# Graph-attention kernel: the setup reordered around the query and key weights, and the first batch's stacks copied head by head

### What does this kernel compute?

```python
q, k, v = (proj(Wq, bq), proj(Wk, bk), proj(Wv, bv))          # x @ W.T + b, by heads
scores = einsum('bhqd,bhkd->bhqk', q, k) / sqrt(32)
attn = softmax(where(adj + eye > 0, scores, -inf))
h = x + (attn @ v) @ Wo.T + bo
x1 = (h - mean) * rsqrt(var + 1e-5) * gamma + beta
feat = x1 @ fc_w.T + fc_b
logits = feat @ q_w.T + q_b + (feat @ k_w.T + k_b).T
m = logits + (1 - adj) * -1e9
out = softmax(where(m >= 0, m, 0.01 * m)) @ feat + x1
```

### Which lines change?

The DMA queue starts with the query and key weights, x and the four columns of query and key bias, each group on its own semaphore; adjacency, the other weights and the constants follow. TensorE, ScalarE and VectorE prepare only the query and key weights at first, then go into the list of steps, and do the setup of the other weights (`other_weights`) between the first batch's projections of group 0 and those of group 1. Setup uses the banks of the scores, of the output and one of the turned tiles, and no more the two shared ones that the projections take. The copies of the first batch's group 0 are 24 DMAs instead of six, four heads after one another with a semaphore for each head, and a head's first score tile waits for that head only.

```diff
@@ -51,6 +51,7 @@
 FIRST, LAST = -1, NB + 1
@@ -237,14 +238,22 @@
         weights_loaded, cols_loaded, const_loaded = sem("weights_loaded"), sem("cols_loaded"), sem("const_loaded")
-        N_WEIGHTS, N_COLS, N_CONST = 6, 3, 12
+        qk_loaded, bias_loaded = sem("qk_loaded"), sem("bias_loaded")
+        N_QK, N_BIAS, N_WEIGHTS, N_COLS, N_CONST = 2, 4, 4, 3, 8
         ident_made = sem("ident_made")
+        setup_banks = [*sm_bank, o_bank, et_bank[1]]
         setup_pe, setup_act, setup_dve = sem("setup_pe"), sem("setup_act"), sem("setup_dve")
 
+
+        def stack_count(g, b):
+
+
+            return stacked[g].of(f"stack{g}", b) - (6 * 16 if g == 0 and b >= 0 else 0)
 
@@ -266,22 +275,27 @@
         @block.sync
         def _(sp):
 
-            for k, w in enumerate((wq, wk, wv, wo)):
+            def load_weight(k, w, signal):
                 sp.dma_start(z[:, k, 0:N].rearrange("p (o i) -> p o i", o=DT),
-                             w.rearrange("(o p) i -> p o i", p=P)).then_inc(weights_loaded, 16)
+                             w.rearrange("(o p) i -> p o i", p=P)).then_inc(signal, 16)
+
+            load_weight(WQ, wq, qk_loaded)
+            load_weight(WK, wk, qk_loaded)
+            sp.dma_start(x_in[:, :, :], rows(x, 0)).then_inc(x_loaded.sem, 16)
+            for k, b in enumerate((bq, bk)):
+                for g in range(NG):
+                    sp.dma_start(bias_col[:, k, g:g + 1], b[g * P:(g + 1) * P].rearrange("(i d) -> d i", i=GH),
+                                 allow_slow_non_contiguous=True).then_inc(bias_loaded, 16)
+            sp.dma_start(adj_in[:, :, :], rows(adj, 0)).then_inc(adj_loaded.sem, 16)
+            load_weight(WV, wv, weights_loaded)
+            load_weight(WO, wo, weights_loaded)
             sp.dma_start(h[0][:, 0:DT, :], fc_w.rearrange("(o p) i -> p o i", p=P)).then_inc(weights_loaded, 16)
             sp.dma_start(kw_col[:, :], k_w.rearrange("a (g p) -> p (a g)", p=P),
                          allow_slow_non_contiguous=True).then_inc(weights_loaded, 16)
-            sp.dma_start(x_in[:, :, :], rows(x, 0)).then_inc(x_loaded.sem, 16)
 
             for col, b in ((bias_col[:, 2, :], bv), (gamma_col[:, :], gamma), (beta_col[:, :], beta)):
                 sp.dma_start(col, b.rearrange("(g p) -> p g", p=P),
                              allow_slow_non_contiguous=True).then_inc(cols_loaded, 16)
-            for k, b in enumerate((bq, bk)):
-                for g in range(NG):
-                    sp.dma_start(bias_col[:, k, g:g + 1], b[g * P:(g + 1) * P].rearrange("(i d) -> d i", i=GH),
-                                 allow_slow_non_contiguous=True).then_inc(const_loaded, 16)
-            sp.dma_start(adj_in[:, :, :], rows(adj, 0)).then_inc(adj_loaded.sem, 16)
             for row, b in ((gamma_row, gamma), (rest_row, beta), (bo_row, bo), (fcb_row, fc_b)):
                 sp.dma_start(row[:, :], b.partition_broadcast(P)).then_inc(const_loaded, 16)
             for row, b in ((qw_row[:, :], q_w), (scratch[:, 2, 0:D], k_w)):
@@ -293,7 +307,16 @@
                 sp.wait_ge(dve_done.sem, max(dve_done.of(f"q_lo{g}", b), dve_done.of(f"k_lo{g}", b)))
                 sp.wait_ge(sm_done.sem, sm_done.of((g + 1) * TILES // 2 - 1, b - 1))
-                for part, (q_part, k_part) in enumerate(((qt_hi, kt_hi), (qt_lo, kt_hi), (qt_hi, kt_lo))):
+                parts = ((qt_hi, kt_hi), (qt_lo, kt_hi), (qt_hi, kt_lo))
+                if g == 0 and b == 0:
+                    for i in range(GH):
+                        for part, (q_part, k_part) in enumerate(parts):
+                            to = slice(DH * part, DH * (part + 1))
+                            for stack_to, src in ((q_stack, q_part), (k_stack, k_part)):
+                                sp.dma_start(f(stack_to[g][to, i, :]), f(src[g][i:P:GH, :]))\
+                                    .then_inc(first_stack[i], 16)
+                    return
+                for part, (q_part, k_part) in enumerate(parts):
                     to = slice(DH * part, DH * (part + 1))
                     sp.dma_start(f(q_stack[g][to, :, :]), f(q_part[g][:, :])).then_inc(stacked[g].sem, 16)
                     sp.dma_start(f(k_stack[g][to, :, :]), f(k_part[g][:, :])).then_inc(stacked[g].sem, 16)
@@ -306,6 +329,8 @@
             def iteration(t):
                 for s in range(TILES):
+                    if t == 0 and s == 0:
+                        sp.wait_ge(setup_pe, 7)
...
-            sp.wait_ge(setup_pe, 7)
@@ -339,32 +363,40 @@
             pe.wait_ge(ident_made, 2)
-            pe.wait_ge(weights_loaded, 16 * N_WEIGHTS)
-            setup_banks = [*shared, *sm_bank][:5] + [o_bank]
-            for k in range(5):
+
+            def turn_weight(k):
...
                                                    src, ident[:, :])
                 last.then_inc(setup_pe, 1)
-            pe.wait_ge(setup_dve, 1)
...
-            pe.wait_ge(setup_dve, 9)
+
+            pe.wait_ge(qk_loaded, 16 * N_QK)
+            turn_weight(WQ)
+            turn_weight(WK)
+
+            def other_weights():
+                pe.wait_ge(weights_loaded, 16 * N_WEIGHTS)
+                pe.wait_ge(ident_made, 4)
+                for k in (WV, WO, FC):
+                    turn_weight(k)
+                pe.wait_ge(setup_dve, 4)
+                for i in range(DT):
+                    for o in range(DT):
...
+                last.then_inc(setup_pe, 1)
+                pe.wait_ge(setup_act, 5)
+                pe.wait_ge(setup_dve, 7)
...
+                last.then_inc(setup_pe, 1)
@@ -487,8 +519,11 @@
             def scores(s, b):
                 g, i, qt = tile(s)
-                if s % (TILES // NG) == 0:
-                    pe.wait_ge(stacked[g].sem, stacked[g].of(f"stack{g}", b))
+                if g == 0 and b == 0:
+                    if qt == 0:
+                        pe.wait_ge(first_stack[i], 6 * 16)
+                elif s % (TILES // NG) == 0:
+                    pe.wait_ge(stacked[g].sem, stack_count(g, b))
@@ -506,6 +541,13 @@
                 for s in range(TILES):
+                    if t == FIRST and s == FIRST_QK:
+                        pe.wait_ge(setup_dve, 3)
+                    if t == FIRST and s == AFTER_QK:
+                        other_weights()
+                    if t == 0 and s == 0:
+                        pe.wait_ge(setup_act, 7)
+                        pe.wait_ge(setup_dve, 10)
@@ -574,31 +616,37 @@
         def _(act):
-            banks = [*shared, *sm_bank]
-            for k in range(4):
+
+            def high_parts(k):
                 act.wait_ge(setup_pe, k + 1)
...
-            act.wait_ge(const_loaded, 16 * N_CONST)
-            act.wait_ge(setup_dve, 9)
+
+            high_parts(WQ)
+            high_parts(WK)
+            act.wait_ge(setup_dve, 3)
+
+            def other_weights():
+                high_parts(WV)
+                high_parts(WO)
+                act.wait_ge(setup_pe, 5)
+                nc.scalar.copy(scratch[:, 6, :], setup_banks[FC][:, :]).then_inc(setup_act, 1)
...
+                last.then_inc(setup_act, 1)
@@ -644,7 +692,11 @@
-                act.wait_ge(stacked[g].sem, stacked[g].of(f"stack{g}", b - 1))
+                if g == 0 and b == 1:
+                    for i in range(GH):
+                        act.wait_ge(first_stack[i], 6 * 16)
+                else:
+                    act.wait_ge(stacked[g].sem, stack_count(g, b - 1))
                 nc.scalar.activation(dst[g][:, :], bank_of[f"{name}{g}"][:, :], ACT.Identity,
                                      bias=bias_col[:, k, g:g + 1]).then_inc(act_done.sem, 1)
@@ -753,19 +807,8 @@
         def _(dve):
-            dve.wait_ge(weights_loaded, 16 * N_WEIGHTS)
-            dve.wait_ge(ident_made, 4)
-            for o in range(DT):
-                last = nc.vector.tensor_scalar(scratch[:, 0, o * P:(o + 1) * P], scratch[:, 1, 0:P], kw_col[:, o:o + 1], None, ALU.add)
...
+
+            def low_parts(k):
                 dve.wait_ge(setup_act, k + 1)
...
-            dve.wait_ge(const_loaded, 16 * N_CONST)
-            nc.vector.tensor_scalar(bias_col[:, 0, :], bias_col[:, 0, :], -SCALE, None, ALU.mult)
+            low_parts(WQ)
+            low_parts(WK)
+            dve.wait_ge(bias_loaded, 16 * N_BIAS)
+            nc.vector.tensor_scalar(bias_col[:, 0, :], bias_col[:, 0, :], -SCALE, None, ALU.mult)\
+                .then_inc(setup_dve, 1)
+
+            def other_weights():
+                dve.wait_ge(weights_loaded, 16 * N_WEIGHTS)
+                dve.wait_ge(ident_made, 4)
...
+                last.then_inc(setup_dve, 1)
+                dve.wait_ge(cols_loaded, 16 * N_COLS)
...
+                last.then_inc(setup_dve, 1)
+                low_parts(WV)
+                low_parts(WO)
+                dve.wait_ge(setup_act, 6)
...
+
+                dve.wait_ge(const_loaded, 16 * N_CONST)
+                dve.wait_ge(setup_pe, 7)
```

(107 more changed lines are left out.)

### What did one profiled run look like?

One profiled execution on the slowest core, in us unless ns is written; L12 is line 12 of the kernel. 1 busy time (PEld: TensorE's weight loads), 2 busy tenths in 40 slices (PEclk: granted clock), 3 DMA queues, 4 the chain that ended last, 5 costly groups with the idle time before them and its releaser, 6 DMA issues. The chain is left out here.

```text
span 983.4 us, 22056 instructions
## 1 busy us (share of the span) xinstructions
PE 932.2 (95%) x7432; PEld 777.8 (79%) x7432; DVE 768.7 (78%) x2012; ACT 796.1 (81%) x1900; POOL 300.5 (31%) x408
## 2 busy tenths in 40 slices
PE   4498999999999999999999999999999999999966
PEld 3276888888888888888788888878887888888755
DVE  3287987979788797978878797888879797887832
ACT  2187988989888897988889798988989898897923
POOL 0002332334333233433214243432323343232441
PEclk8699999999999999999999999999999999999988
DMA  5576856666575666657476665737666564756100
GB/s 150 85 110 149 118 141 108 130 119 99 136 116 133 108 130 129 109 126 117 123 119 133 123 129 109 118 124 116 150 111 129 108 108 130 118 120 108 44 22 22
DMA packets 74430, 112.59 MB, mean 114 GB/s; under 512 B 6736, under 2 KB 33360, under 8 KB 74320
## 3 DMA queue, kind: packets, MB, share of 16 engines
q1 hardware_dynamic: 74320, 111.18, 58.8%
HBM read 52.44 MB, written 8.39 MB: 62 GB/s over the span
## 5 line engine op out<-in xcount | busy, mean ns | idle before, releaser
L912 DVE CUSTOM_DVE_ANT_0 sm_bank<-sm_bank,masks 128x512 f32<-128x512 f32 x512 | 352.3, 698 | 124.1 <-PE sm_bank L494 121.2
L679 ACT ACTIVATE e<-sm_bank,row_min 128x512 f32<-128x512 f32 x512 | 355.3, 696 | 41.9 <-DVE row_min L912 41.9
L504 PE MATMUL et_bank<-ident,e 128*128 128x128 f32 x2048 | 307.9, 272 | 3.2 <-DVE e_t L920 1.9
L504 PEld LDWEIGHTS et_bank<-ident,e 128*128 128x128 f32 x2048 | 251.6, 140 | 42.5 <-issue 7.3
L494 PE MATMUL sm_bank<-k_stack,q_stack 96*128 96x512 f32 x512 | 248.0, 485 | 13.5 <-DMA k_stack<-kt_lo 12.7
L671 ACT COPY e_t<-et_bank 128x512 f32<-128x512 f32 x272 | 161.0, 592 | 16.1 <-PE et_bank L504 14.2
L920 DVE COPY e_t<-et_bank 128x512 f32<-128x512 f32 x240 | 164.4, 685 | 11.8 <-PE et_bank L504 10.2
L494 PEld LDWEIGHTS sm_bank<-k_stack,q_stack 96*128 96x128 f32 x512 | 97.2, 190 | 43.5 <-issue 25.5
L443 PE MATMUL o_bank<-e_t,v 128*32 128x256 f32 x2048 | 123.8, 382 | 0.0
L476 PE MATMUL shared<-feat,z 128*128 128x256 f32 x512 | 121.6, 381 | 0.8 <-ACT z L621 0.8
L679 ACT ACTIVATION_READ_ACCUMULATOR e<-sm_bank,row_min 128x1 f32 x512 | 106.9, 209 | 0.0
(11 more groups left out here) (110 smaller groups left out, 1578.9 us busy)
## 6 DMA issues: line engine op xcount, KB each, us to landing
adj_in<-in_adj SPq DMA_DIRECT2D x32, 1024.0 KB, 5.3
q_stack<-qt_hi SPq DMA_DIRECT2D x64, 256.0 KB, 7.1
k_stack<-kt_hi SPq DMA_DIRECT2D x64, 256.0 KB, 7.2
x_in<-in_x SPq DMA_DIRECT2D x16, 512.0 KB, 6.4
q_stack<-qt_lo SPq DMA_DIRECT2D x32, 256.0 KB, 7.1
k_stack<-kt_lo SPq DMA_DIRECT2D x32, 256.0 KB, 11.1
h<-in_x SPq DMA_DIRECT2D x16, 512.0 KB, 3.9
out_y<-h SPq DMA_DIRECT2D x32, 256.0 KB, 6.8
```

Of the source, the lines that this page charges most:

```text
L504: last = nc.tensor.transpose(et_bank[n % TURNED][:, c * P:(c + 1) * P], e[:, n % ROOM, c * P:(c + 1) * P], ident[:, :])
L679: nc.scalar.activation(e[:, k, :], sm_bank[n % SCORED][:, :], ACT.Exp, scale=-1.0, bias=row_min[:, k:k + 1], accum_out=row_sum[:, g, qt, i ...
L912: nc.vector.tensor_tensor_reduce(bank[:, :], bank[:, :], mask[b % 2][:, qt * N:(qt + 1) * N], 1.0, -LOWEST, ALU.add, ALU.min, row_min[:, k ...
```

### What were the times without the change?

| | before |
|---|---|
| median of three runs | 985.23 us (985.12 to 985.61) |
| the profiled execution | 985.61 us, span 983.4 us |
| TensorE matmul busy | 932.2 us (95%) |
| VectorE, ScalarE, GpSimd busy | 768.7, 796.1, 300.5 us |
| mean granted TensorE clock | 0.981 of full speed |
| DMA queue of the kernel's transfers | 58.8% of 16 engines' span |

### What happened to the run time?

Run time went down by 1.6%.

| | before | after |
|---|---|---|
| median | 985.42 us (985.12 to 986.05, 4 runs) | 969.85 us (967.01 to 972.13, 4 runs) |
| ratio | | 0.9841, 95% interval 0.9812 to 0.987 |
| the profiled execution | 985.61 us, span 983.4 us | 967.68 us, span 965.4 us |
| TensorE matmul busy | 932.2 us | 929.8 us |

The account below looks back on a forecast made before the run. TensorE was taken to bound the steady state, a serial chain the start. Fourth head's first tile 15 us earlier, less a clock fraction: 985.2 - 14.5 = 970.7 us; predicted 970.5 us, 966.5 to 975 at 8 in 10.

Parts of the forecast that it names:

- The chain moves up by about 12 us: Setup before the first stack copy: x rounded at about 9.5 us, not 21.66; copies start near 19, not 31.00.
- The other weights hide in the wait for the copies: Setup during the first copies: the other weights done by about 27 us and the masks by 30 us.
- The copies change less: First batch's stack copies: 24 issues at 0.66 us take 15.8 us; fourth head's first tile at about 37, not 51.91.
- Less a fraction for the clock: First score tiles: TensorE's lower clock while waiting for heads takes a fraction off the 15 us gain (0.68 there before).
- Work behind moves up one for one: All work after the first tiles: it moves up by the full gain, 985.2 - 14.5 = 970.7 us.
- The way to a slower kernel: Small copies cost about 1.4 us each, fourth head lands after 52, later copies queue: about 988 us; slower 0.02.

Follow-up runs that it names:

- the second trace: Profile of the changed kernel run again with no edit, on another occasion than its first four runs; that set measured 969.7 us, 0.9843 of before.
- the first trace: Profile of the changed kernel with no further edit, from its first four runs (median 969.85 us, ratio 0.9841); the profiled execution took 967.68 us.

### Why was the prediction right, and where its steps were off?

The main cause of the measured 15.6 us: the first batch's query and key projections no longer wait for the setup of the other weights. With that setup put ahead of x again, and the new order of loads and the copies by head left in, the kernel took 983.3 us against 984.75 us before (ratio 0.9989, interval 0.9975 to 1.0003), and its first copy went out at 31.23 us as before the change. The whole change, run a second time, took 969.7 us against 984.79 us before, ratio 0.9843. The new order of loads has a smaller part, by an estimate. In the trace before, x landed at 9.62 us and the last key bias column at 10.82; with that column 0.2 us ahead of the rounding of x, as in the second trace of the changed kernel (10.15 and 10.38), the old order would let the rounding start near 11.0 us, 0.6 to 3 us later than in the two traces (8.10 and 10.38). No run measured this part by itself.

- **The chain moves up by about 12 us.** The prediction put the rounding of x at 9.5 us and the first copy near 19, against 21.66 and 31.00 before. Two traces of the changed kernel show 8.10 and 14.72, and 10.38 and 19.27. The second is near what was forecast. In the first the copy start was off by over 4 us: moving the whole chain up by 12 us keeps the projections at the pace of before, 0.43 us a matmul, and there they ran 0.23 us apart. Against the second trace, that pace saves 2.2 us from the first to the last of twelve matmuls (2.63 us against 4.83), and the earlier landing of the last key bias column (7.73 against 10.15) lets the first one start 2.3 us sooner. The two come apart: with transposes put into TensorE's later waits, the column landed at 7.95 and TensorE waited as long ahead of the projections as in the first trace (1.65 us against 1.61), but they ran 0.43 us apart and the first copy left at 16.62. What sets the pace there is open.
- **The other weights hide in the wait for the copies.** Forecast: masks done by 30 us. The first row minimum on VectorE, which waits for them, started at 25.55 and 29.78 us. So they do hold back the first tile: its matmul started 3.6 and 4.0 us ahead of its minimum, against 0.9 us before. They do not hold back the seventh tile, which waits for a DMA.
- **The copies change less.** With the new setup and the six whole-group copies the kernel took 971.5 us, 1.8 us more than with copies by head, whose first tile's matmul came 7.2 us and its minimum 4.2 us sooner from the same start. Twenty-four issues had a pitch of 0.64 us (0.66 was taken), so the fourth head, and not the first, decides: its first tile, the seventh in order, came at 31.51 and 36.03 us, forecast 37. On the old setup the copies by head alone brought 4.5 us, so the two parts do not add up: 13.3 and 4.5 apart, 15.1 together.
- **Less a fraction for the clock.** 0.5 us was taken off; this term was too small in the first trace and about right in the second. The first trace took 3.49 us from the seventh to the eighth tile, at a granted clock of 0.52, where the second took 2.19 us; and it lost another 1.6 us at the 36th tile, where the granted clock was 0.57 from 72.5 to 76.5 us. Two of the other traces have such a low stretch at the 36th tile (new setup with whole-group copies, old setup with copies by head) and lose 1.5 and 1.6 us there; the four without one lose nothing. From 20.4 us ahead at the seventh tile the first trace ended 18.3 us ahead; the second went from 15.9 to 15.7.
- **Work behind moves up one for one.** In both traces the distance to the kernel before stays within 0.6 us from the 40th to the last of the 512 tiles.
- **The way to a slower kernel** was small copies at 1.4 us each. They were issued every 0.64 us and one with no other transfer beside it landed 2.1 us after its issue, so it did not come about.

The point forecast of 970.5 us (its sum gave 970.7) thus rests on the later kind of start: the execution of the second trace took 970.01 us, that of the first 967.68 us. That the measured median came within 0.7 us of it is partly luck: the four runs were 967.01, 967.68, 972.01 and 972.13 us, none near their median of 969.85, and no trace shows one of 972 us. What decides which start an execution takes was not settled: issuing the 1 MB of adjacency only after the bias columns made them land early (7.26 us), but gave 969.1 us; in its trace the held-back loads kept the first copy until 15.94 us, and the fourth head's last copy landed 3.6 us after its issue.

The Trainium skill, "DMA: Bandwidth & Descriptors", section "Queues, rings and completion order", says that completion is not in the order of issue on an issuing engine. The trace agrees: in the second trace the adjacency, issued at 4.93 us, landed at 13.07, while of the four weight loads issued behind it, which share a semaphore, the first counts as landed at 11.67 and the third at 12.88. The same page, section "Rules for kernel authors", advises to join many small transfers into a large one. Here six large copies did land sooner as a whole, 13.7 us after the first issue against 16.7 us for twenty-four small ones, and the kernel with the small ones was still 1.8 us faster by the medians, as its first tile starts when the first quarter has landed.

### What carries over to other kernels?

Look at a setup as a chain: find which loads and operations the first stage of the steady work needs, and put all else behind that stage, into a wait that is there anyway. With the order of the loads changed but the work that waits for them left in place, nothing clear of noise was gained here (ratio 0.9989, interval 0.9975 to 1.0003), though the copies by head were in as well. When a transfer is cut into pieces so that work can start early, count on the last piece, not the first: 7.2 us at the first tile's matmul were 3.7 us at the fourth head's first tile and 1.8 us in the time.

### What did the runs show of the hardware that was not expected?

Programs with equal first loads start differently: a bias column of 4-byte elements, issued at 4.3 us ahead of 1 MB of adjacency, landed at 7.1 to 10.2 us, and the projections behind it ran at either of TensorE's two levels. In the second trace of the changed kernel the matmuls were 0.43 us apart from 12.4 to 17.3 us although the stretch's clock column says 1.00; the pitch of equal matmuls is the safer reading there.

Copies of 256 KB between on-chip tiles queued behind one another at a DMA share of 1.06 and moved 137 GB/s (22 to 24 us of the whole-group kernel); copies of 64 KB, issued one every 0.64 us, moved 98 GB/s at a share of 0.27 (22 to 24 us of the changed kernel). The busy share of the DMA engines is thus, in these stretches, no measure of what they could still move.
